# One TensorE signal per step of an edge pipeline, in place of a signal per product

## The edit

In attention, the semaphores for query products and for sums become one, `stepped`, that TensorE raises once a step: with the last query product of the step, or, in the last steps that have none, with the second sum. The query products come last in a step, behind both sums and both clears. All that waited for a tile's sum (the copies out on ScalarE, and the reuse of weighed values and one-hot matrices) now waits for the end of the step that made it; the copy that waited for a duo's first sum waits for the whole duo. In the convolution the turned columns no longer signal: VectorE's copy of them waits for the duo's sums, which come later in the same TensorE step.

```diff
@@ gcn_edges, TensorE
                         for j in range(2):
-                            tr = t.transpose(g.ps[:, k % TURN_BANKS, j * P:(j + 1) * P], hot[:, k, j, :], g.ident[:])
-                        tr.then_inc(hot_turned, 1)
+                            t.transpose(g.ps[:, k % TURN_BANKS, j * P:(j + 1) * P], hot[:, k, j, :], g.ident[:])
@@ gcn_edges, VectorE: make_hot, copy_columns
-                    need(v, hot_turned, n - RING + 1)
                     need(v, summed, n - RING + 1)
...
-                    v.wait_ge(hot_turned, RING * i + k + 1)
+                    v.wait_ge(summed, RING * i + k + 1)
@@ attention_edges
+        def need_summed(eng, duos):
+            if isinstance(duos, int) and duos <= 0:
+                return
+            eng.wait_ge(stepped, duos + LAG_SUM - LAG_Q)
@@ attention_edges, ScalarE
-                def evacuate(t, words, w, first_of_block=None):
+                def evacuate(n, j, words, w, first_of_block=None):
...
-                    need(act, summed, t)
-                    need_apart(act, evacuated, t)
+                    need_summed(act, n + j)
+                    need_apart(act, evacuated, 2 * n + j)
                     act.copy(dest, source).then_inc(evacuated, 1)
...
-                        evacuate(2 * n + 1, words, w)
+                        evacuate(n, 1, words, w)
...
-                        need(act, summed, 2 * (n - HRING + 1))
+                        need_summed(act, n - HRING + 1)
...
-                        evacuate(2 * n, words, w + 1, 2 * turn + slot // DUOS if slot % DUOS == 0 else None)
+                        evacuate(n, 0, words, w + 1, 2 * turn + slot // DUOS if slot % DUOS == 0 else None)
...
-                        need(act, q_ready, n - HRING + 1)
+                        need(act, stepped, n - HRING + 1)
...
-                        need(act, summed, 2 * (n - WRING + 1))
+                        need_summed(act, n - WRING + 1)
@@ attention_edges, TensorE
                         for j in range(2):
-                            t.matmul(own[j], hot[:, slot % HRING, j, :], wv[:, slot % WRING, j, :],
-                                     start=False, stop=True, skip_group_check=True).then_inc(summed, 1)
+                            mm = t.matmul(own[j], hot[:, slot % HRING, j, :], wv[:, slot % WRING, j, :],
+                                          start=False, stop=True, skip_group_check=True)
+                            if j == 1 and not at(LAG_Q):
+                                mm.then_inc(stepped, 1)
                             need(t, evacuated, 2 * n + j)
                             clear(following[j])
...
-                        mm.then_inc(q_ready, 1)
+                        mm.then_inc(stepped, 1)
@@ attention_edges, VectorE
-                        v.wait_ge(q_ready, n + 1)
+                        v.wait_ge(stepped, n + 1)
...
-                        need(v, summed, 2 * (n - WRING + 1))
+                        need_summed(v, n - WRING + 1)
```

More of the change, by code:

```diff
@@ L722, in gcn_edges @@
         hot_t8_stored = [sem(f"gc_hot_t8_stored{b}") for b in range(2)]
-        hot8_made, hot_turned, hot_t8_made = sem("gc_hot8_made"), sem("gc_hot_turned"), sem("gc_hot_t8_made")
+        hot8_made, hot_t8_made = sem("gc_hot8_made"), sem("gc_hot_t8_made")
         kt = sb("br_kt", [P, 2, P])
@@ L1505, in attention_edges @@
         staged = sem("at_staged")
-        (t_cast, h_cast, q_ready, multiplied, scored, weighed, weighed_too, summed, evacuated, cleared) = (
-            sem("at_t_cast"), sem("at_h_cast"), sem("at_q_ready"), sem("at_multiplied"), sem("at_scored"),
-            sem("at_weighed"), sem("at_weighed_too"), sem("at_summed"), sem("at_evacuated"), sem("at_cleared"))
+        (t_cast, h_cast, stepped, multiplied, scored, weighed, weighed_too, evacuated, cleared) = (
+            sem("at_t_cast"), sem("at_h_cast"), sem("at_stepped"), sem("at_multiplied"), sem("at_scored"),
+            sem("at_weighed"), sem("at_weighed_too"), sem("at_evacuated"), sem("at_cleared"))
         (scores_turned, softened, ends_ready, crossed, tops_ready, lowered, faded, weights_ready, merging, merged) = (
@@ L1676, in _ @@
                 all_turns(act, turn)
-                evacuate(NT, words, LOT - 1)
+                evacuate(PAIRS, 0, words, LOT - 1)
             @block.tensor
```

## The computation

```python
# convolution
h = x @ W
out = segment_sum(h[src] * norm[:, None], dst)
# one of three attention layers
scores = sum(Q[dst] * typed(K[src], W_E, edge_type)) / scale * mu[edge_type]
e = exp(scores - segment_max(scores, dst)[dst])
w = e / (segment_sum(e, dst)[dst] + 1e-10)
agg = segment_sum(V[src] * w[..., None], dst)
# then a projection, two layer norms and a feed-forward part per node
```

## The kernel as it stood

| | us |
|---|---|
| median of 3 runs | 6871.25 |
| lowest, highest | 6864.91, 6873.28 |
| the profiled execution's own time | 6869.73 |
| span of its profile | 6868.0 |

### Its profile

One profiled execution on the slowest core, in us unless ns is written; L12 is line 12 of the kernel. 1 busy time (PEld: TensorE's weight loads), 2 busy tenths in 40 slices (PEclk: granted clock), 3 DMA queues, 4 the chain that ended last, 5 costly groups with the idle time before them and its releaser, 6 DMA issues. The chain is left out here.

```text
span 6868.0 us, 132378 instructions
## 1 busy us (share of the span) xinstructions
PE 5509.6 (80%) x28202; PEld 4234.8 (62%) x28203; DVE 4600.6 (67%) x11941; ACT 3389.8 (49%) x10991; POOL 4023.0 (59%) x3905
## 2 busy tenths in 40 slices
PE   1466666687888887998888888889898888888997
PEld 1244444476666665887766666678786666666883
DVE  6533333446888887775588888867547888887775
ACT  6333333444666666222466666632245666664223
POOL 0477777546777775333677777723357777773330
PEclk9899999989999999999999999999999999999995
DMA  2344444488777776003877777710188777773003
GB/s 97 118 139 142 138 142 140 153 256 264 233 236 233 237 234 186 28 31 107 288 235 235 237 233 235 235 41 31 30 289 249 238 234 234 237 236 99 31 29 117
DMA packets 594891, 1185.42 MB, mean 173 GB/s; under 512 B 87559, under 2 KB 354015, under 8 KB 594639
## 3 DMA queue, kind: packets, MB, share of 16 engines
q0 software_dynamic: 239984, 774.78, 38.8%
q1 hardware_dynamic: 327087, 389.19, 17.2%
q10 hardware_dynamic: 27696, 20.06, 1.0%
HBM read 979.58 MB, written 210.56 MB: 173 GB/s over the span
## 5 line engine op out<-in xcount | busy, mean ns | idle before, releaser
L1603 POOL DMA_INDIRECT at_kv<-kv_table,at_stage x2496 | 2487.0, 996 | 818.4 <-issue 580.3
L1700 PE MATMUL ps<-at_wv,at_hot 128*128 128x264 f32 x4992 | 1561.4, 407 | 506.7 <-DVE at_wv L1800 475.2
L1619 ACT COPY sums<-ps x2499 | 947.1, 379 | 996.8 <-PE ps L1700 987.8
L1700 PEld LDWEIGHTS ps<-at_wv,at_hot 128*128 128x128 f32 x4992 | 771.3, 190 | 931.5 <-DVE at_wv L1800 734.0
L1713 PE MATMUL ps<-sums,at_hot_t 128*128 x4992 | 1312.4, 387 | 26.7 <-DVE at_prod L1782 17.9
L1782 DVE TENSOR_TENSOR at_prod<-ps,at_kv 128x512 f32<-128x512 f32 x1248 | 857.5, 687 | 590.1 <-DMA at_kv<-kv_table,at_stage 549.5
L1713 PEld LDWEIGHTS ps<-sums,at_hot_t 128*128 128x128 f32 x4992 | 872.1, 194 | 259.6 <-issue 22.2
L776 POOL DMA_INDIRECT gc_rows<-x_scaled,gc_stage x832 | 808.7, 972 | 269.9 <-issue 240.1
L1823 DVE TENSOR_REDUCE at_score<-at_prod 128x16 f32<-128x512 f32 x1248 | 844.9, 677 | 0.9
L1800 DVE TENSOR_TENSOR at_wv<-at_kv,at_weight 128x462 f32<-128x462 f32 x1248 | 786.0, 630 | 9.6 <-PE ps L1700 5.4
L838 PE MATMUL ps<-gc_rows,gc_hot 128*128 128x256 f32 x1664 | 539.9, 420 | 305.9 <-DMA gc_rows<-x_scaled,gc_stage 304.1
(11 more groups left out here) (332 smaller groups left out, 7403.4 us busy)
## 6 DMA issues: line engine op xcount, KB each, us to landing
kv_table<-pj_v SPq DMA_DIRECT2D x147, 396.0 KB, 3.6
kv_table<-pj_k SPq DMA_DIRECT2D x147, 384.0 KB, 2.8
at_hot_t<-hot_columns SPq DMA_DIRECT2D x156, 256.0 KB, 4.3
at_kv<-kv_table,at_stage POOLq DMA_INDIRECT x2496, 3.9
at_hot<-hot_rows SPq DMA_DIRECT2D x156, 256.0 KB, 4.8
at_rec<-block_records SPq DMA_DIRECT2D x156, 226.0 KB
an_x<-x_state SPq DMA_DIRECT2D x75, 256.0 KB, 2.8
x_state<-an_out SPq DMA_DIRECT2D x75, 256.0 KB, 2.2
```

Source lines behind the costliest of these rows:

```text
L1603: nc.gpsimd.indirect_dma_start(kv[:, 2 * k + j, :], None, g.tab_d.rearrange("t n c -> (t n) c"), bass.IndirectOffsetOnAxis(index, 0)).then ...
L1619: act.copy(dest, source).then_inc(evacuated, 1)
L1700: t.matmul(own[j], hot[:, slot % HRING, j, :], wv[:, slot % WRING, j, :], start=False, stop=True, skip_group_check=True).then_inc(summed, 1)
```

## Expected

The prediction took GpSimd's gathers, not TensorE, to pace the edge parts. The convolution at 0 and attention's loop at about 0, plus slower fill and drain of 1 us a layer (+3 us), gave 6874 us, range 6852 to 6908.

## Measured

New time over old: 1.0374, so slower.

The changed kernel takes 7129.9 us (median of 8 runs, 7122.85 to 7135.23) against 6872.91 us before (8 runs): a ratio of 1.0374, 95% interval 1.0363 to 1.0385, some 257 us slower. The range of the prediction ended at 6908 us.

The account below looks back on a forecast made before the run.

Parts of the forecast that it names:

- The convolution: Convolution: VectorE's copy waits for sums that follow the gather anyway; with VectorE 60% idle, the change was priced at 0.
- GpSimd's gathers pace the edge parts: Edge parts, before the change: paced by GpSimd's gathers of 996 ns with about 0.3 us between two, not by TensorE.
- the figure for a step: Attention: 155 POOL instructions fill 200 us, so a step of two gathers was said to take about 2.58 us.
- The loop (copies behind the query products, next clear behind the copies): Attention, TensorE and ScalarE: copies start behind the query products and the next second clear waits for them; 2.2 to 2.4 us.
- the 0.1 to 0.3 us for the wait and the clear: Part of the attention loop's estimate: time for the next step's second clear to wait for the copies and run.
- longer than 2.08 but below GpSimd's 2.58: Attention: the 2.2 to 2.4 us loop exceeds today's unhindered step but not GpSimd's step, so the sum is about 0.
- the 16-duo ring: Attention: the ring was said to take up jitter, supporting a sum of about 0; no separate size given.
- an unhindered step: Attention before the change: a TensorE step read from the timeline, 2002.95 to 2005.03, as 2.08 us.
- The strongest way to the other side: Attention: loop plus softmax chain's TensorE work and VectorE waits passes 2.58 us; 0.04 us over 1248 steps costs 50 us, 6921 us.

## Review

### Why the prediction was wrong

The main cause of the 257 us: in the changed kernel the copies out of PSUM start only behind 1.1 us of query products, and TensorE's next clears wait for these copies. That closes a loop of TensorE and ScalarE of 2.52 us, which sets the pace of three steps in each block of eight (1.28 us of the 1.65 that a block got longer). In one more step the same wait delays TensorE's load of its next registers (0.57 us); the other steps gave 0.20 back. That the wait is the cause is shown by undoing only the copies' wait (6900.5 us, 1.0041 of before), by putting back instead the waits for the reuse of weighed values and one-hot matrices, so that only the copies are late (7129.5 us, the full loss), and by keeping the one signal a step but moving the query products ahead of the sums (6875.1 us, 1.0015). The share of the register load is read from the traces and not tested by a run of its own.

1. The convolution, where VectorE's copy of turned columns now waits for the sums, was priced at 0. Right: attention's first gather starts at 1596.0 us before and at 1596.1 us with the change.

2. GpSimd's gathers pace the edge parts before the change. Right as a mean: VectorE waited 549.5 us in total for gathered rows, against 71.0 us with the change. But the figure for a step was low. The prediction divided 200 us by 155 GpSimd instructions and took 2.58 us; the count holds index copies besides the gathers. The gathers' own row gives (2487.0 + 818.4) / 1248 = 2.65 us, and the blocks of eight steps measure 21.39 us, or 2.67 us a step.

3. The loop (copies behind the query products, next clear behind the copies) was seen, with its members, and put at 2.2 to 2.4 us. It measured 2.52: the query products took 1.12 us in it, not 1.03, and 0.18 us passed from their end to the next copy, where 0.11 had been read behind the sums; the 0.1 to 0.3 us for the wait and the clear was right (0.06 + 0.20). The size is not what decided: with ScalarE's cast of one-hot rows moved from between the two copies to behind them, the loop was 2.40 us, the top of the estimate, and the kernel still lost 2.69% (7057.4 us).

4. The step that failed: "longer than 2.08 but below GpSimd's 2.58, and the 16-duo ring takes up jitter". It set the loop beside the mean step. Steps aren't alike: in a block of 21.39 us, four steps with softmax work or register loads take 3.03, 3.32, 2.72 and 3.69 us (steps 4, 5, 6 and 0 of the eight), 12.76 together, so that the other four must be done in 8.63 us, 2.16 each. They ran at 2.07 to 2.40; three of them (2, 3 and 7) had next to nothing above the 2.08 us of an unhindered step. Of the long ones, steps 0 and 5 gave back only 0.15 and 0.07 us with the change. A loop of 2.5 us doesn't fit: 0.4 us more in each of steps 2, 3 and 7. Step 4 got 0.57 us longer by a term that the prediction didn't have at all: TensorE's load of registers, 1.6 us, stands in its program behind the clear that waits for the copies. It started 0.37 us ahead of the query products of the step before, and 0.47 us behind their start with the change, and TensorE stood 1.19 us instead of 0.61 between the transpose of the softmax chain and the next sum. A ring in front of the gathers can't take that up, since it comes in every block. Per block 1.65 us, in 156 blocks (52 in each of 3 layers) 257 us.

5. The strongest way to the other side, named at 6921 us and part of a chance of 0.25, was near the mechanism that came, but not the same: the loop, with the softmax chain's extra work and its waits, was to pass 2.58 us. The loop itself stayed below that, at 2.52, and the two steps with the rest of the softmax work (5 and 6) didn't get longer (3.25 and 2.71 us against 3.32 and 2.72). Its price was a guess of 0.04 us a step; it was 1.65 / 8 = 0.21.

6. Fewer signals gained nothing that shows: with one signal a step and the query products first, 1.0015 of before (1.0005 to 1.0025). The Trainium skill, on the page TensorE: Matmul & The Clock Gate, section "The cost: per-tile semaphore tail", says of small matmuls packed side by side into the array that increments on every tile's matmul serialize, at 26.3 ns each in its fit, and that a single one on the last is sound. The matmuls here aren't packed so; taken over all the same, two increments less in 1248 steps would be an estimate of 66 us of TensorE's time by that page. No run here shows such a gain, and where the increment stands weighed far more than how many there are.

What stays open: with the copies released once for both sums of a duo, ahead of the query products, the kernel took 6900.8 us (1.0052). Late reuse and the convolution are ruled out, so the first copy's later start is left. In the trace of that run the register load starts later than before and step 4 of a block takes 3.21 us instead of 3.03, 28 us over 156 blocks; but the first copy's wait wasn't run by itself.

### What to carry to other kernels

When signals are merged, ask what work of the producer now stands between a result and its signal, and whether the producer itself waits, a step later, for what the consumer does with that result: the work in between then lies on a loop. Set the loop's length against the shortest steps, those in which the engine catches up, not against the mean step. If one signal a step is wanted, place it behind the result that comes back round, and put work that nobody on the loop waits for ahead of it. Look also at what stands in the producer's program behind a wait that gets longer: here a load of 1.6 us that matmuls had covered came into the open.

### What the runs showed that I had not expected

TensorE's busy share of the whole span was 80% in both kernels, 257 us apart: the share said nothing about the slack. What had no slack could be seen only by splitting the block into its steps.

The granted clock in the convolution stretch of 600 to 700 us was 1.00 before (all at 2.4 GHz) and 0.90 in the changed kernel, a mean of the two levels; TensorE's busy time there rose from 62.85 to 67.23 us. That isn't laid to the change: in the kernel before, the stretches of 500 to 600 and 900 to 1000 us were at 0.93 and 0.95. GpSimd did 80 instructions in the 100 us in both, so the stretch went no slower.
